# A selective-scan layer with two layer norms on eight cores: SyncE's order of weight loads, output stores and residual loads around a chunk's start

### What does this kernel compute?

```python
# x: (8, 4096, 1024) float32; D_INNER = 2048, D_STATE = 16
def mamba(x):
    u, z = split(x @ in_proj_w.T)                    # 2 x 2048
    u = silu(causal_depthwise_conv4(u))
    dt_in, B = split(u @ x_proj_w.T)                 # 1 and 16
    delta = softplus(dt_in * dt_w[:, 0] + dt_b)
    A = -exp(A_param)
    def step(h, (d_t, b_t)):                         # over 4096 steps
        h = exp(A * d_t[..., None]) * h + d_t[..., None] * b_t[:, None, :]
        return h, einsum('bdn,bn->bd', h, b_t)
    y = scan(step) + u * D_param
    return (y * silu(z)) @ out_w.T + out_b

def ffn(x):
    xr, xk = mu_r*x + (1-mu_r)*x_prev, mu_k*x + (1-mu_k)*x_prev
    return sigmoid(xr @ W_r.T) * (square(relu(xk @ W_k.T)) @ W_v.T)

x = layernorm(x + mamba(x))
x = layernorm(x + ffn(x))
```

### What does the change do?

In tile m = 0 of a chunk SyncE now issues the loads of quarter 0 and quarter 1 of the output weights one behind the other; quarter 2 is issued at the end of tile 1 and quarter 3 at the end of tile 2, each behind `rows_out`. The four output stores of chunk c-2 leave their place in the middle of tile 0: blocks 0 and 1 are stored at the end of tile 0, behind `rows_out`, blocks 2 and 3 in tile 1, ahead of the second `rows_in`. After the last chunk `last_loads`, which begins with the last residual, is issued ahead of the stores of blocks 0 and 1. The waits of each transfer stay as they were.

```diff
--- before.py
+++ after.py
@@ -547,13 +547,19 @@
                 w.wait_ge(d_wk[q % 2], wk_v(c - 1, 2 + q // 2) - 16)
                 sync.dma_start(out=s_wk[q % 2], in_=wv_bf[q]).then_inc(d_wk[q % 2], 16)
 
+            def store_y(tb):
+                t0 = (c - 2) * TC + tb * 128
+                w.wait_ge(a_o, ev(c - 2, NT, tb))
+                w.wait_ge(d_out[tb], (c - 2) * 16)
+                sync.dma_start(out=y_out[t0:t0 + 128, :], in_=xm(c - 2)[:, tb, :]
+                               ).then_inc(d_out[tb], 16)
+
             if 0 <= g + 1 < TILES:
                 rows_in(g + 1, 0)
                 load_wx(g + 1)
-            if post and m in (0, 2):
-                load_out_even(m)
-            if post and m in (1, 3):
-                load_out_odd(m)
+            if post and m == 0:
+                load_out_even(0)
+                load_out_odd(1)
             if m == 0 and 0 <= c - 1 < LAST:
                 if c >= 2:
                     w.wait_ge(*full("v", c - 2, 3, 1))
@@ -581,13 +587,9 @@
                 w.wait_ge(d_wz[g % 2], (g + 2) // 2 * 16)
                 sync.dma_start(out=s_wz[g % 2][:], in_=win_bf[16 + (g + 2) % KE]
                                ).then_inc(d_wz[g % 2], 16)
-            if m == 0 and live(c - 2):
-                for tb in range(NT):
-                    t0 = (c - 2) * TC + tb * 128
-                    w.wait_ge(a_o, ev(c - 2, NT, tb))
-                    w.wait_ge(d_out[tb], (c - 2) * 16)
-                    sync.dma_start(out=y_out[t0:t0 + 128, :], in_=xm(c - 2)[:, tb, :]
-                                   ).then_inc(d_out[tb], 16)
+            if m == 1 and live(c - 2):
+                store_y(2)
+                store_y(3)
             if c == 0 and m < 4:
                 for e in range(4 * m, 4 * m + 4):
                     w.wait_ge(d_cast_u[e], 16)
@@ -619,6 +621,15 @@
                                    ).then_inc(d_xm[tb], 16)
             if 0 <= g + 2 < TILES:
                 rows_out(g + 2)
+            if post and m == 1:
+                load_out_even(2)
+            if post and m == 2:
+                load_out_odd(3)
+            if c == NCH and m == 0:
+                last_loads()
+            if m == 0 and live(c - 2):
+                store_y(0)
+                store_y(1)
             if c == LAST and m == 5:
                 w.wait_ge(d_cast_o, 8 * 16)
                 w.wait_ge(*full("z", LAST * KE - 1))
@@ -626,8 +637,6 @@
                 w.wait_ge(*full("out", LAST - 1, 3, 1))
                 for q in (1, 2):
                     sync.dma_start(out=out_w(LAST, q), in_=wout_bf[q]).then_inc(d_last_o[q], 16)
-            if c == NCH and m == 0:
-                last_loads()
         for i in range(8):
             keep_wx(i)
         for c, m in SLOTS:
```

### Where does the old version spend its time?

One profiled execution on the slowest core, in us unless ns is written; L12 is line 12 of the kernel. 1 busy time (PEld: TensorE's weight loads), 2 busy tenths in 40 slices (PEclk: granted clock), 3 DMA queues, 4 the chain that ended last, 5 costly groups with the idle time before them and its releaser, 6 DMA issues.

```text
span 3386.2 us, 51354 instructions; the slowest of 8 cores (3351.4 to 3386.2 us)
## 1 busy us (share of the span) xinstructions
PE 2619.3 (77%) x12640; PEld 1289.6 (38%) x12640; DVE 2885.0 (85%) x2948; ACT 2425.7 (72%) x3836; POOL 2702.5 (80%) x1220
## 2 busy tenths in 40 slices
PE   6457767878778887888868887878868888767786
PEld 2122224334443344433433344433434334433355
DVE  4668888899978998899988999889988999898963
ACT  3557665788758886688857887688866887666745
POOL 1779888888878887888878888788878888788840
PEclk9667868899988998989999999889989899877888
DMA  7787767655475545655466544755456555554431
GB/s 146 204 170 172 167 140 186 185 162 144 158 190 160 168 134 181 175 153 170 133 186 187 170 142 150 201 163 164 149 183 165 156 152 161 180 167 132 127 132 64
DMA packets 417840, 544.38 MB, mean 161 GB/s; under 512 B 45937, under 2 KB 334606, under 8 KB 412626
## 3 DMA queue, kind: packets, MB, share of 16 engines
q1 hardware_dynamic: 404690, 513.76, 50.6%
q0 software_dynamic: 12864, 27.34, 6.2%
HBM read 406.31 MB, written 176.69 MB: 172 GB/s over the span
## 4 chain that ended last, share of the span: by engine, by line
PE 27%; ACT 19%; DVE 18%; issue 15%; POOL 9%; DMA 8%; SPq 3%; ACTq 0%; DVEq 0%; POOLq 0%
PE p_d L642 16%; DVE s_hall L1324 14%; ACT s_dec L962 8%; POOL s_hb L1514 6%; PE p_Y L642 6%; PE p_e L642 4%; DMA s_wkb<-wout_bf 3%; DMA dl_rows<-s_sp 3%; POOL s_sp L1505 2%; ACT L962 2%; ACT s_mix L1102 1%; SPq L432 1%; PE p_d L755 1%; ACT s_sp L1000 1%; DVE p_Y L1332 1%
## 5 line engine op out<-in xcount | busy, mean ns | idle before, releaser
L1514 POOL TENSOR_TENSOR s_hb<-s_hall,s_brep 128x1024 fp32r<-128x1024 f32 x1024 | 2403.9, 2369 | 453.6 <-DVE s_hall L1324 372.5
L1324 DVE TENSOR_TENSOR_SCAN s_hall<-s_dec,s_state,p_B 128x512 f32<-128x512 f32 x2032 | 2429.7, 1259 | 65.7 <-ACT s_state L969 40.4
L962 ACT ACTIVATE s_dec<-p_e 128x1024 f32<-128x1024 f32 x1024 | 1046.7, 1022 | 649.9 <-PE p_e L642 552.6
L642 PE MATMUL p_Y<-s_hb,s_sel 128*128 128x512 f32 x2048 | 847.6, 503 | 214.2 <-POOL s_hb L1514 212.4
L642 PE MATMUL p_e<-s_x,s_wx 64*128 64x512 bf16 x2048 | 431.6, 413 | 291.7 <-ACT s_dec L962 232.8
L642 PEld LDWEIGHTS p_Y<-s_hb,s_sel 128*128 128x128 f32 x2048 | 382.0, 213 | 404.8 <-issue 364.8
L642 PEld LDWEIGHTS p_e<-s_x,s_wx 64*128 64x128 bf16 x2048 | 113.7, 94 | 702.4 <-issue 702.4
L1505 POOL TENSOR_TENSOR s_sp<-s_f,s_sp 128x1026 bf16<-128x1026 f32 x128 | 272.0, 2125 | 82.4 <-ACT s_sp L1000 77.7
L642 PE MATMUL p_d<-s_xbf,s_wz 128*128 128x512 bf16 x1024 | 299.1, 394 | 0.8 <-DVE s_mix L1395 0.5
L642 PE MATMUL p_d<-s_xbf,s_win 128*128 128x512 bf16 x896 | 286.3, 423 | 13.2 <-DMA s_win<-win_bf 7.7
L962 ACT ACT_TABLE_LOAD x128 | 164.2, 1283 | 45.5 <-PE p_e L642 40.4
(11 more groups left out here) (127 smaller groups left out, 2852.7 us busy)
## 6 DMA issues: line engine op xcount, KB each, us to landing
s_x<-dl_rows SPq DMA_DIRECT2D x512, 256.0 KB, 4.6
dl_rows<-s_sp SPq DMA_DIRECT2D x128, 512.0 KB, 3.2
dl_rows<-s_sp SPq DMA_DIRECT2D x256, 256.0 KB, 3.6
s_wz<-win_bf SPq DMA_DIRECT2D x128, 256.0 KB, 6.6
s_wx<-wx_bf SPq DMA_DIRECT2D x128, 256.0 KB, 4.8
s_win<-win_bf SPq DMA_DIRECT2D x112, 256.0 KB, 3.8
s_wb<-wout_bf SPq DMA_DIRECT2D x15, 1024.0 KB, 7.7
s_wkb<-wv_bf SPq DMA_DIRECT2D x30, 512.0 KB, 6.1
```

What stands on the lines that cost most here:

```text
L642: return pe.matmul(out, lhsT, rhs, start=first, stop=last, skip_group_check=True)
L962: act.activation(flat(dec_of(P)), p_e[:], AF.Exp).then_inc(a_exp, 1)
L1324: dve.tensor_tensor_scan(out=h_of(g, p)[:, j, :], data0=dec_of(P)[:, j, :], data1=s_brep[g // KE % 2][:] if first else p_B[:], initial=s_s ...
L1514: pool.tensor_tensor(out=s_hb[P % 3][:], in0=h_of(g, p)[:], in1=s_brep[g // KE % 2][:].unsqueeze(1).to_broadcast([128, 2, TC]), op=OP.mult ...
```

### How long did it take before?

| | |
|---|---|
| time, median of 3 (lowest to highest) | 3383.44 us (3381.37 to 3388.8) |
| profiled execution, span of the slowest core (core 3) | 3386.2 us |
| spans of the eight cores | 3351.4 to 3386.2 us |
| busy share PE / DVE / ACT / POOL | 77% / 85% / 72% / 80% |
| mean granted TensorE clock, core 3 | 0.897 |
| DMA queue q1: MB, share of 16 engines | 513.76, 50.6% |

### Did it help?

Faster: a run takes 2.8% less time than it did.

The changed kernel takes 3295.85 us (median of four), the kernel before 3382.4 us in the same comparison. In some executions of either kernel the cores of one die show a lower granted clock and take longer; that median still holds one of them (3324.0 us), the ratio leaves it out: 0.9716, 95% interval 0.9684 to 0.9749, which of 3382.4 us is 96 us (85 to 107 us). In the profiled executions the spans of the eight cores went from 3351.4 to 3386.2 us down to 3259.5 to 3299.6 us; their means differ by 90.8 us. The gain is therefore given as 91 to 96 us.

A forecast was written before the change was run, and what follows sets the result against it. The scan pipeline sets the pace across tiles, SyncE's queue at chunk starts. Gains of 73.8, up to 19, 6 and 6 us sum to 105 us; 80 us were kept, giving 3303 us, range 3275 to 3338 us.

The forecast's parts named there:

- The stalls at the odd quarters: At chunk starts TensorE waits for odd weight quarters, 73.8 us over the kernel; earlier issue should end nearly all of it.
- The clock after a stall: TensorE is slow after a stall, 15 matmuls in 3.40 us against 1.80 us; twelve such waits give up to 19 us more.
- Which part of the change would do it: Issuing quarter 1 a tile earlier and quarter 3 about half a tile earlier should end nearly all of 73.8 us.
- rows that no longer stand behind the stores: In SyncE's queue, rows freed from standing behind the stores: perhaps 1 us in each of six chunks, 6 us.
- Quarter 3: Its load, issued about half a tile earlier, was counted among those ending nearly all of the 73.8 us of waits.
- The deduction of up to 36 us for the residual: TensorE wants x's residual earlier while its load still follows stores: up to 6 us wait in each of six chunks.
- Absorption by the scan pipeline: The scan pipeline (VectorE, ScalarE, GpSimd) will absorb some of the gain; no separate size was given.
- the two deductions: Residual waits of up to 36 us and some absorption by the scan pipeline; with them 80 us of gain were kept.
- the gross sum of 105 us: Total gain before deductions: 73.8 us waits, up to 19 us slow matmuls, 6 us rows, 6 us at the end.
- The tail: At the kernel's end the residual need not follow four stores; 6 us counted of an 8.32 us chain step.
- The slower side: First tile's two 1 MB quarters and residual delay rows: 12 us in seven chunks, plus 36 us residual, 3398 us; chance 0.03.

### Why was the prediction right, and which of its steps missed?

**The main cause.** Before, SyncE came to the output stores in the middle of a chunk's first tile and stood there until ScalarE had finished the second norm; the rows, quarter 1 of the output weights and the residual stood behind them in the same queue. TensorE, at the odd quarter, ran out of work, and the step from tile 0's gate to tile 1's took 32.7 us in chunks 2 to 7 where the changed kernel needs 21.6 us. It is the standing still that costs: with stores of full size in their old place that need not wait for the norm the step was 22.0 us, and with a sixteenth of the bytes but the wait kept it was 31.6 us. SyncE's own waits for the norm on core 3 say the same (total us, times, longest): before, with the narrow stores, with stores that need not wait, and in the changed kernel.

```profile
SPq L99 <- ACT s_xm L1087: 188.1, 28, 52.1
SPq L99 <- ACT s_xm L1088: 187.8, 28, 52.9
SPq L99 <- ACT s_xm L1095: 54.5, 4, 52.3
SPq L99 <- ACT s_xm L1096: 1.7, 3, 0.7
```

Four of the 28 waits, 54.3 us, belong to the last four stores behind the last chunk; the other 24 are 133.8 us, 22 us in each of six chunks. Quarter 1's buffer was not what held it back, though the description of the kernel has each buffer filled as soon as its last reader is done: in the changed kernel that load goes out in tile 0, at 1273.16 us in chunk 3, right behind quarter 0 at 1272.62 us. This place gave 70.2 of the 92.5 us that the gates and the tail account for as a mean of the cores.

**The stalls at the odd quarters (right).** The forecast took 73.8 us of waits, those of core 3, as removable, and up to 19 us more for TensorE's slow clock after each. The waits vanished on all cores (67.6 us as their mean before). The two steps that held them became 70.2 + 15.9 = 86.1 us shorter in sum, 18.5 us more than the waits; the next paragraph shows where these lie.

**The clock after a stall (right).** At quarter 1 of chunk 3 before, TensorE stood still for 9.4 us and then ran at a granted clock of 0.50, the lower level, 1.2 GHz: 15 matmuls took 3.40 us. At quarter 3 it stood still for 3.7 us and ran at 0.50 again. After, at the same quarter 1 and with no stall ahead of it, 15 matmuls take 1.80 us, and the granted clock from 1309 to 1313 us is 1.00, which is 2.4 GHz. The windows of core 3, two before (quarter 1, quarter 3) and then one after (stretch, length, busy us of PE, PEld, DVE, ACT, POOL, granted clock, DMA share, GB/s):

```profile
1345.80:1349.20 3.40, 3.40 (x17) 2.41 (x18) 0.00 (x0) 0.00 (x0) 0.00 (x0) 0.50 1.03 253
1395.50:1400.00 4.50, 4.50 (x20) 2.88 (x20) 2.57 (x3) 0.00 (x0) 4.50 (x3) 0.50 0.90 226
```
```profile
1309.00:1313.00 4.00, 3.81 (x30) 2.58 (x28) 4.00 (x4) 3.67 (x7) 4.00 (x3) 1.00 0.90 273
```

The Trainium skill says of this, in "TensorE: Matmul & The Clock Gate", section "Part 1: The HAM clock gate", that "the default state is throttled, and activity releases the throttle"; the rows agree, with 0.50 behind each stall and 1.00 where TensorE had worked on.

The same 896 matmuls of the odd quarters, before and after, on the slowest core of each (x count, busy us, mean ns):

```profile
L642 PE MATMUL p_d<-s_wkb,s_u 128*128 128x256 bf16 x896 | 147.5, 309 | 0.0
L651 PE MATMUL p_d<-s_wkb,s_u 128*128 128x256 bf16 x896 | 125.9, 276 | 0.0
```

As means of the eight cores they took 144.6 us and 124.9 us, 19.7 us less, against the up to 19 us of the forecast. The waits of 67.6 us and these 19.7 us make 87.3 us, and the two steps gave 86.1 us.

**Which part of the change would do it (missed).** The forecast put the gain on issuing quarter 1 a tile earlier, and only 1 us per chunk on rows that no longer stand behind the stores. TensorE's waits for rows did fall by about that, from 6.4 to 0.6 us as means of the cores, but the stores held up the weights and the residual as well. With quarter 1 alone early the step stayed at 27.7 us, 6.2 us above the changed kernel's in each of six chunks, held up by rows and then by the residual, and the kernel kept only a ratio of 0.9917. With the stores alone moved the step was 24.1 us and the ratio 0.9888. The two overlap: 33.2 and 51.7 us alone, 69.3 us together. The total held because both were in the change; had only the load been moved, the same reasoning would have promised too much.

**Quarter 3 (right).** The forecast counted its stall as one that its own earlier issue would end. So it was: with quarters 2 and 3 put back to the start of tiles 2 and 3, 15.6 of the 15.9 us were lost.

**The deduction of up to 36 us for the residual (missed).** The forecast held the residual's load at its old time and moved only TensorE forward. But with the stores gone from tile 0, SyncE moved forward too: in chunk 3 the load was issued at 1305.3 us and wanted at 1314.4 us, and the waits for it summed to 2.9 us on the slowest core and to nothing on five of the eight. The feared wait is real in another kernel: with quarter 1 alone early it was 19.0 us on core 3, as the stores were still in front. With the stores alone moved it was 11.3 us there, with the load of quarter 1 issued in tile 1, 6.4 us ahead of the residual in chunk 3. So it takes both moves to be rid of it.

**Absorption by the scan pipeline (missed).** The forecast expected the scan pipeline to take up part of the gain. The changed kernel gave back at most 1.7 us in any other step, and the waits, the slow matmuls and the 5.8 us of waits for rows, 93.1 us together, made two steps 86.1 us shorter: at most some 7 us were absorbed, an estimate from these sums. That is why the kernel gained 91 to 96 us and not 80 us; of the 25 us that the two deductions took from the gross sum of 105 us, 9 to 14 us were missing in the end. That the forecast came as near as it did owes something to luck: with the full 36 us taken off for the residual, a wait that hardly appeared, it would have been 69 us.

**The tail (right).** Six us were forecast for the last residual ahead of the stores, 6.4 us were measured, and with this part alone the tail was 111.6 to 112.1 us on the four cores whose clock was not lowered, from a mean of 118.1 us.

**The slower side.** The forecast's way to a slower kernel was rows queueing behind two 1 MB loads and the first residual in tile 0. They do queue: the three loads are issued within 1 us of each other (1272.62 to 1273.58 us in chunk 3), and the rows issued right behind them, from 1275.91 us, landed 10.6 and 13.2 us after their issue, where the same rows took 4.2 and 5.6 us before. But nobody stood waiting for them: TensorE's waits for the rows `s_x` were 10.0 us on core 3 before and none after, at most 2.4 us on any core after. The step behind the loads is 21.4 to 22.2 us in all seven chunks.

### What carries over to other kernels?

In a queue that issues in program order, look for the issue that waits for the latest event and ask what stands behind it; a store of results that nobody needs soon should come behind the loads and row transfers that engines need next. To tell a blocking wait from the traffic of the same transfer, shrink the bytes with the wait kept, and keep the bytes with the wait taken away (from data that nothing writes). When one wait is removed, move every transfer behind it in time as well before forecasting a new wait: the same queue that was late carries them all.

### What did the runs show of the hardware?

The row of an issue shows neither the wait ahead of it nor the bytes behind it. Each of the four stores of chunk 3 is an entry of 0.33 to 0.34 us in SyncE's queue, at full size and with a sixteenth of the bytes alike; the 4.63 us of their merged row (4.62 us with the narrow stores) are four entries and the waits for the next normalised block between them, and the 20 us for which SyncE stood before the first are in no row. The bytes move afterwards: the full stores landed 2.6 to 3.3 us after their issue and the narrow ones 1.5 us, and quarter 1 is an entry of 0.34 us that landed 9.25 us after it began. The Trainium skill says the same in "Perfetto Trace Analysis", section "DMA Instruction — HWDGE (DVE, Sync)": the movement of the data isn't in the profiled window of the instruction, so a transfer that looks fast may still be under way.

Four full stores from a 128 x 128 matrix that is read eight times over, right behind 2.5 MB of loads, were entries of 0.64 to 3.64 us instead, 9.60 us in all. That run was not made to tell the form of the source from the queue ahead of it, and which of the two made the entry longer stays open.
